# A recommendation tower in FP32: V by accumulating transposes, own terms and table products in another order

## What was changed

V's 39 products with the identity become transposes, which still accumulate into the bank. VectorE makes the own terms of class 0 before the mixed terms of class 1 instead of after them, and the first of group 0's two picks between them; the table product for that pick moves from behind the mixing to behind the fourteenth mixing block. Since `vh_mixed` now counts in another order, the V blocks wait for other values. In group 0 the across products of class 0 come behind both classes' inner products. The dummies go from 20 to 16 and from 4 to 1.

```diff
-WARM_CTX, WARM_MIX = 20, 4
+WARM_CTX, WARM_MIX = 16, 1
-A_WHOLE = (0, 1, 2, 3)
+A_WHOLE = (1, 2, 3)
...
-            def pick(g, c):
-
-                for n in [n for n in picks(g) if OH_PAIRS[n][1] // NH == c]:
+            def pick(g, c, first=0, end=None):
+
+                for n in [n for n in picks(g) if OH_PAIRS[n][1] // NH == c][first:end]:
...
             mixed_terms(0)
+            own_terms(0)
+            pick(0, 1, 0, 1)
             mixed_terms(1)
-            own_terms(0)
             own_terms(1)
             build_a(0)
-            pick(0, 1)
+            pick(0, 1, 1)
             build_b(0)
...
-                if kind == "v_ac":
-                    pe.wait_ge(vh_mixed, 2)
-                else:
-                    pe.wait_ge(vh_mixed, 3 if c < NH else 4)
+                pe.wait_ge(vh_mixed, 3 if kind == "v_ac" or c < NH else 4)
                 r, v = (MC, vh_ac) if kind == "v_ac" else (P, vh_in)
                 for i in range(m):
-                    last = pe.matmul(ps[0:r, i * H:(i + 1) * H], v[:, c + i, :], ident[:, :], start=False, stop=(i == m - 1))
+                    last = pe.matmul(ps[0:r, i * H:(i + 1) * H], v[:, c + i, :], ident[:, :], start=False, stop=(i == m - 1),
+                                     is_transpose=True)
...
             for n in range(EARLY):
                 prepare(n)
+                if n == at[("mix", NH, 1)]:
+                    look_up(0, picks(0)[:1])
...
-            look_up(0, picks(0))
+            look_up(0, picks(0)[1:])
```

## What the kernel has to compute

```python
e = jnp.stack([tbl_f[ids[:, f]] for f in range(26)], axis=1)      # 512 x 26 x 32

def _cin_layer(x_prev, x0, W, b):
    return jnp.einsum('bik,bjk,hij->bhk', x_prev, x0, W) + b[None, :, None]

x1 = _cin_layer(e, e, W1, b1)          # W1: 128 x 26 x 26
x2 = _cin_layer(x1, e, W2, b2)         # W2: 128 x 128 x 26
z = jnp.sum(jnp.concatenate([x1, x2], axis=1), axis=-1)
h = jnp.concatenate([z, dense_ctx], axis=1)
h = jnp.maximum(h @ W_top1 + b_top1, 0.0)
h = jnp.maximum(h @ W_top2 + b_top2, 0.0)
y = h @ W_top3
```

## Baseline

| | |
|---|---|
| time before, median of 3 runs | 147.79 us (147.45 to 148.04) |
| the profiled execution's own time | 146.88 us |
| its span | 145.1 us |
| PE busy | 137.2 us (95%) |
| DVE busy | 101.9 us (70%) |
| ACT busy | 68.3 us (47%) |
| chain that ended last | PE 92%, ACT 5%, issue 2% |
| granted TensorE clock | 1.00 in every stretch |

### Its profile

How to read it: one execution, slowest core, us unless ns; L and a number is a source line. 1 busy time by engine, 2 the same in 40 slices (tenths; PEclk the granted TensorE clock), 3 DMA queues, 4 the chain that set the end, 5 groups by cost and what they waited for, 6 DMA issues and landing times.

```text
span 145.1 us, 5345 instructions
## 1 busy us (share of the span) xinstructions
PE 137.2 (95%) x2303; PEld 124.6 (86%) x2303; DVE 101.9 (70%) x344; ACT 68.3 (47%) x165; POOL 81.2 (56%) x90
## 2 busy tenths in 40 slices
PE   5999999999929989999999999999999999999994
PEld 5999976776828779999879999988999999899992
DVE  6987649999995799999669999926999980000000
ACT  1939980384586590024458501545840237870142
POOL 3778778777787777777877777777760000000000
DMA  5974103459621143100004221000321000212000
GB/s 109 411 174 127 40 9 89 142 149 273 189 64 18 20 83 84 18 14 18 14 14 65 67 61 18 14 18 16 67 58 55 5 0 5 41 41 70 5 0 1
DMA packets 8761, 9.66 MB, mean 67 GB/s; under 512 B 2881, under 2 KB 7743, under 8 KB 8433
## 3 DMA queue, kind: packets, MB, share of 16 engines
q1 hardware_dynamic: 5566, 7.94, 18.8%
q0 software_dynamic: 2624, 1.35, 6.6%
q10 hardware_dynamic: 548, 0.04, 0.3%
HBM read 8.28 MB, written 1.04 MB: 64 GB/s over the span
## 4 chain that ended last, share of the span: by engine, by line
PE 92%; ACT 5%; issue 2%; POOL 0%; POOLq 0%
PE h2y L765 16%; PE ring L721 8%; PE h2y L770 8%; PE ring L749 6%; PE ring L667 6%; PE ring L729 6%; PE h1p L645 6%; PE h2y L819 5%; PE ring L700 5%; PE ring L687 3%; PE ring L722 3%; PE ring L730 3%; ACT r L913 3%; PE ring L758 2%; PE ring L684 2%
## 5 line engine op out<-in xcount | busy, mean ns | idle before, releaser
L363 POOL DMA_INDIRECT emb<-in_tbl,idx x82 | 80.3, 979 | 26.3 <-issue 24.7
L765 PE MATMUL h2y<-t_in,v_in 128*128 128x128 f32 x208 | 24.0, 275 | 0.0
L765 PEld LDWEIGHTS h2y<-t_in,v_in 128*128 128x128 f32 x208 | 23.8, 192 | 0.2
L721 PE MATMUL ring<-r,l 64*64 64x52 f32 x512 | 18.6, 220 | 3.0 <-ACT r L913 2.7
L721 PEld LDWEIGHTS ring<-r,l 64*64 64x64 f32 x512 | 16.6, 134 | 5.3 <-issue 3.7
L930 ACT COPY t_in<-ring 128x416 f32<-128x416 f32 x32 | 15.2, 534 | 12.5 <-PE ring L722 12.5
L722 PE MATMUL ring<-r,l 64*64 64x52 f32 x512 | 18.6, 221 | 0.3 <-issue 0.3
L722 PEld LDWEIGHTS ring<-r,l 64*64 64x64 f32 x512 | 16.6, 134 | 0.4 <-issue 0.4
L945 ACT ACTIVATE z<-h2y,kb 128x128 f32<-128x128 f32 x4 | 1.5, 367 | 32.8 <-PE h2y L770 32.8
L567 DVE TENSOR_TENSOR l<-sg_b,l 128x192 f32<-128x192 f32 (+5 forms) x72 | 16.1, 297 | 0.0
L567 DVE TENSOR_TENSOR l<-sg_a,l 128x192 f32<-128x192 f32 (+5 forms) x72 | 15.8, 298 | 0.0
(11 more groups left out here) (141 smaller groups left out, 234.3 us busy)
## 6 DMA issues: line engine op xcount, KB each, us to landing
w2t<-in_L_rec_W SPq DMA_DIRECT2D x1, 1664.0 KB
emb<-in_tbl,idx POOLq DMA_INDIRECT x82, 3.3
octet<-in_octet_ids SPq DMA_DIRECT2D x1, 1125.0 KB
wt<-in_W_top SPq DMA_DIRECT2D x2, 512.0 KB, 9.0
small_tbl<-in_tbl SPq DMA_DIRECT2D x8, 125.0 KB
gram_scratch<-t_in SPq DMA_DIRECT2D x4, 169.0 KB
gram<-gram_scratch SPq DMA_DIRECT2D x4, 126.0 KB
w<-in_L_rec_W SPq DMA_DIRECT2D x1, 338.0 KB, 3.1
```

What stands on the lines that cost most here:

```text
L363: pool.indirect_dma_start(out=emb[:, g, f * K:(f + 1) * K], out_offset=None, in_=a[f"tbl_{f}"][:, :], in_offset=bass.IndirectOffsetOnAxis( ...
L721: pe.matmul(banks[h][0:HALF, s], l[r, t, 0:HALF], fields, start=True, stop=True)
L765: last = pe.matmul(z2p, v_in[:, j, :], t_in[:, j, :], start=(start and j == 0), stop=(stop and j == NF - 1))
```

## A guess before measuring

TensorE and ScalarE in turn were taken to bound the kernel until the first T blocks, then TensorE almost without waits. T 3.0 us earlier, at about 40 us, gave 147.79 - 3.0 = 144.8 us, range 143.6 to 146.5.

## Measured

Change in run time: +1.3%.

The changed kernel took 150.07 us in the median of four runs (149.29 to 151.68) against 147.81 us before. The ratio leaves out the execution of 151.68 us, a slow one that lies 1.6% above the fastest. It is 1.0127, 95% interval [1.0071, 1.0183]: slower by 1.3%, where 2% faster was forecast. Measured again, among the experiments, the same kernel took 148.82 us against 147.93 us, ratio 1.0070 [1.0030, 1.0110]. It is slower both times, by less the second time.

What follows compares the result with a forecast made beforehand.

Steps and rivals of the forecast that it cites:

- What T gains at its start reaches the end: Behind the first T blocks: TensorE runs almost without a wait, so T's 3.0 us earlier start shortens the kernel by 3.0 us.
- The last singles are ready by 36 us: VectorE, group 0: with one pick and the across products moved, last singles come by 36 us instead of 38.4, ahead of ScalarE.
- The front: Ahead of V: little gain left; fewer dummies free up to 1.9 us, the moved table product adds 0.9 us amid the mixing.
- near 15 us: Mixing: the moved table product's tables, asked for behind 1.7 MB of weights, probably land then, so TensorE waits there.
- dropping seven dummies takes time off the queue: TensorE's queue in front: seven dummies fewer take up to 1.9 us off it (eight instructions are 1.16 us).
- about as before: End of the mixing: unchanged, because TensorE waits for the moved table product's tables.
- The transposes: V blocks, 24.9 to 40.4 us: 39 instructions fewer free some 4.2 us of TensorE; T starts 3.0 us earlier.
- ScalarE would become the limit: V blocks: after the first fill of R, about 1.8 us earlier, ScalarE's copies and other two fills set the pace.

## Looking back

### Why the prediction was wrong

The forecast was 144.8 us, 3.0 us faster; measured was 150.07 us, 2.3 us slower. The main cause of the slowdown is that TensorE ran out of instructions in the last group: 2.6 us of standing still there in the first profile, 1.9 us in a second. Most of the forecast gain had been lost before that, at the front and on the way from group 0 to group 1. The step of the prediction that failed is the one that joined the gain to the end: that TensorE runs behind the start of T almost without a wait, so that what T gains arrives.

**The cause of the slowdown: instruction pages.** TensorE's instructions come by DMA in pages of 16 KB, and the change left out 53 matmul passes with their loads, 106 instructions ahead of the T blocks. From there on every page ends at another place. In group 3 TensorE then stood still twice, 2.6 us in one profile and 1.9 us in another, each time until 1.2 to 1.5 us after a page had landed. In the second profile the kernel was 0.4 us ahead of the one before at the end of group 2 and 1.2 us behind at the end of group 3. With 53 tiny passes put in ahead of T, in idle time, the changed kernel took 148.01 us instead of 150.07 (148.82 when it was measured again, which by the intervals of the ratios is not clearly more) and group 3 went from 25.22 to 22.97 us, 22.60 in the kernel before. With 150 tiny instructions put into the kernel before, so that its pages fall as in the changed one, it took 149.05 us instead of 147.85, with stalls of 1.5 us at the same two places. The prediction had no term for this.

Why it bites in the T blocks can be read from the rows. There a pair of T blocks is 64 passes and 64 loads in 0.93 us, the four across blocks are 256 instructions in 3.0 us, and successive pages are fetched 3.4 to 5.0 us apart. So in these stretches TensorE uses up instructions faster than they arrive and must live on what had been fetched ahead; that is worked out from the rows, not tried. The Trainium skill, "Runtime: NRT & Kernel Launch", section "Instruction fetch mechanics", describes these blocks of 256 instructions, fetched by the engine's own DMA queue, and calls the cost of crossing one mostly hidden. Here the traces agree with the block size (18 pages for 4606 instructions, stalls 256 instructions apart) and disagree with the cost: it was 1.9 to 2.6 us in one group.

**"What T gains at its start reaches the end": it did not.** This was the step that mattered most for the forecast gain. It was read from TensorE having almost no waits after 43 us. But VectorE goes from its first pick of group 1 to its last fill of R for that group without a pause, and from the start of the one to the start of the other it takes 18.2 to 18.3 us in every kernel: 47.77 to 65.94 us before, 48.34 to 66.51 after, 47.31 to 65.53 with the across products put back, 48.20 to 66.42 with the transposes alone. T of group 1 follows 1 us later. VectorE had been just fast enough to be invisible in TensorE's waits. A lead of 1.5 to 2.4 us of T in group 0 can reach T of group 1 only as far as that first pick moves, and in these three kernels it moved by -0.5 to +0.6 us. VectorE had idled 1.96 us before that pick in the kernel before, so up to that much could have come through. In the changed kernel VectorE was late itself; with the transposes alone TensorE's table product for the pick came late, at the lower clock.

**"The last singles are ready by 36 us": they were ready at 39.0.** VectorE had been given 1.94 us of products to do later, so that it should reach the last rows of group 0 sooner. It did, at 34.4 us, and the rows landed only at 38.2; VectorE idled 3.74 us, and the 1.94 us of products then stood behind the wait. That made VectorE 2.4 us later at the end of group 0's work (41.4 to 43.8 us), and TensorE waited 1.4 and 1.2 us for it in groups 0 and 1. How much this cost is not shown. With those products back ahead of the gather the changed kernel took 148.06 us, with both waits gone, but TensorE then stood 0.8 us for a page where the first of them had been; and in the second profile of the changed kernel, without that repair, the rows were taken at 37.4 us, the first wait was 0.4 us and the second was not there. The prediction had not asked when the gather lands. In the kernel before, VectorE took these rows at 37.6 us with no idle time, so nothing showed that they had only just come; the row of a consumer that never waits gives an upper bound of the arrival and no more.

**The front: right in kind, too small.** That the moved table product would wait for its tables was foreseen ("near 15 us"); it started at 16.3 us, after 1.3 us of waiting. That dropping seven dummies takes time off the queue was true of the queue only: the bias rows came at 9.4 us, and the mixing began 0.7 us earlier, not 1.9. So the mixing ended 1.7 us later (21.7 against 20.0 us) and not "about as before", and the V blocks began 0.9 us later. T of group 0 came 1.5 us earlier and not 3.0. With the transposes alone it came 2.4 us earlier, so some 0.8 us of the shortfall are the other moves, the front above all.

**The transposes: right in kind, their worth for T somewhat too large.** 39 of 78 instructions went, and the V blocks took 12.0 us instead of 15.5. That ScalarE would become the limit was right too: TensorE waited 1.15 us for a copy amid the V blocks (0.24 before) and 3.7 us for the last fill of R (2.7 before). But the first fill moved 1.4 us earlier with the transposes alone and 0.5 us in the changed kernel, where 1.8 had been reckoned, and T 2.4 us where it was 3.0. Alone in the kernel before, with the places of the pages kept, they made T of group 0 2.4 us earlier and the kernel 0.8% faster (146.89 us, ratio 0.9917). Of the rest of the lead the profile shows that it met VectorE's 18.2 us and 6.8 us at the lower clock.

**The clock, which the prediction did not reckon with.** The granted clock was 1.00 throughout in the profile before. Of 48 repeated executions of that kernel 4 had a mean clock of 0.977 or less; of 10 repeated ones of the changed kernel 7 had. In the kernel with the transposes alone, executions at 0.977 took 147.0 us and those at 0.988 took 146.1, against 148.1 us at 0.988 before. So the lower clock probably takes back part of what the transposes give and adds to the slowdown; it is not all of it, since the changed kernel took 149.97 us in its first profile, where the clock was 1.00 in every stretch, against 147.5 us for the kernel before at 1.000. This is read from the record of the executions; nothing was run to test it.

What stays open: with the places restored and the across products put back, the changed kernel took 147.45 us, ratio 0.9986 [0.9938, 1.0034], 1.4 us less than the changed kernel beside it. So the two repairs together undo the slowdown; how much each of them does is not shown. Why this kernel is not as fast as the one with the transposes alone (146.89 us) was not tried. At a mean clock of 0.988 it took 147.0 against 146.1 us, on different chips, so the clock does not seem to be the reason. The moved table product with its 1.3 us of waiting is the likeliest part; that is argued, not shown.

### What to carry to other kernels

An engine without waits may have another one running level with it: before adding a gain to the end, take the next stage and measure the longest unbroken run of every engine that feeds it. Work moved behind a DMA wait is exposed, and work that fits into the wait costs nothing, so ask when the data lands and not when the consumer takes it. And where an engine issues many short instructions, its instruction pages are a resource: after a change to their number, look for idle time of the name "issue", or of a releaser that the program never waits for, and try a few harmless instructions in idle time before judging the change. Where the granted clock differs between executions, compare those with the same clock too.

### What the runs showed of the hardware

- A stage of TensorE can be held up by the fetch of its own instructions. The stall ended 1.4 to 1.5 us after the page's landing in the four cases read first, and 1.2 to 1.5 us after it in group 3 of the second profile of the changed kernel and of the kernel before with 75 tiny passes; a page took 0.9 to 1.4 us to move in most cases.
- The same number of instructions modulo a page gave the same two places of stalling in kernels that otherwise had nothing of the change in common, while the length ranged from 1.5 to 2.6 us.
- The granted clock fell to 0.50 (1.2 GHz) soon after T of group 0 began in the profiles of all six experiments, for 3.4 to 6.8 us, and not in the profile of the kernel before nor in the first one of the changed kernel. This stretch of the changed kernel with its across products put back, 41 to 46 us (busy times as above, then the granted clock 0.66):

```profile
41.00:46.00 5.00, 4.49 (x192) 4.52 (x192) 4.81 (x11) 2.59 (x7) 3.78 (x5) 0.66 0.09 20
```

  TensorE had stood idle for 3.7 us before it in this kernel, but for only 0.7 us in the kernel before with 75 tiny passes, where the clock fell as well; and it did not fall after 3.7 us of idling in the first profile of the changed kernel. The Trainium skill, "TensorE: Matmul & The Clock Gate", section "Part 4: PE-mode transpose", says that transposes are not counted as the engine's activity in the way that products are. The executions lean that way: the mean clock was 0.977 or less in 25 of 54 executions of the kernels with transposes in V and in 5 of 56 of those with products there. But the clock also fell in the kernel before with the passes, whose V blocks are products, and the kernels differ in more than this. The cause of the fall stays open.
